# Thirteen one-column copies instead of one at the head of VectorE's program

### What does this kernel compute?

```python
def xattn(up, down, Wq, Wk, Wv, Wskip):            # up (32, 64, 512), down (32, 64, 128)
    q = einsum('oc,bcn->bon', Wq, up)
    k = einsum('oc,bcm->bom', Wk, down)
    v = einsum('oc,bcm->bom', Wv, down)
    attention = softmax(einsum('bcn,bcm->bnm', q, k) / sqrt(64), axis=-1)
    return einsum('oc,bcn->bon', Wskip, up) + einsum('bnm,bcm->bcn', attention, v)

def ffn(x, A, B, Wr):                              # 64 experts, top 16, rank 16
    xf = x.reshape(-1, 512)
    top_vals, top_idx = top_k(xf @ Wr.T, 16)
    G = zeros((2048, 64)).at[arange(2048)[:, None], top_idx].set(softmax(top_vals))
    h = einsum('nd,krd->nkr', xf, A)
    return 2.0 * einsum('nkr,kdr->nd', h * G[:, :, None], B).reshape(x.shape)

x = x + tanh(g_xattn) * xattn(_layernorm(x), ctx, Wq, Wk, Wv, Wskip)
x = x + tanh(g_ffn) * ffn(_layernorm(x), A, B, Wr)
```

### What does the change do?

The buffer `copied_zero` gets thirteen columns instead of one, and VectorE copies the constant zero into each of them, one copy each, instead of into its only one.

```diff
+COLUMNS_COPIED = 13
...
-    copied_zero = sb("copied_zero", [P, 1])
+    copied_zero = sb("copied_zero", [P, COLUMNS_COPIED])
...
             nc.vector.memset(g_bd[:], 0.0).then_inc(zeroed, 1)
-            nc.vector.tensor_copy(copied_zero[:], nc.const_aps.tensor(0.0, (P, 1), F32))
+            for n in range(COLUMNS_COPIED):
+                nc.vector.tensor_copy(copied_zero[:, n:n + 1], nc.const_aps.tensor(0.0, (P, 1), F32))
```

### Where does the old version spend its time?

How to read it: one execution, slowest core, us unless ns; L and a number is a source line. 1 busy time by engine, 2 the same in 40 slices (tenths; PEclk the granted TensorE clock), 3 DMA queues, 4 the chain that set the end, 5 groups by cost and what they waited for, 6 DMA issues and landing times.

```text
span 47.6 us, 1190 instructions; the slowest of 8 cores (47.0 to 47.6 us)
## 1 busy us (share of the span) xinstructions
PE 42.9 (90%) x335; PEld 37.1 (78%) x335; DVE 28.3 (60%) x93; ACT 27.3 (57%) x78; POOL 19.1 (40%) x30
## 2 busy tenths in 40 slices
PE   0997999999995999999999999999999999999700
PEld 0995779887864554779999999999888889999600
DVE  0200733899687595695898996899998506030120
ACT  0093133499999999659999999699943000000000
POOL 2300040022958678055289999402999000000000
PEclk9999999999999999999999999999999999999999
DMA  0079579899999999830000000000000000332003
GB/s 0 5 217 285 153 123 199 262 375 365 324 299 334 330 320 310 348 131 0 0 0 0 0 0 14 0 0 0 0 0 7 0 0 14 116 111 91 19 4 106
DMA packets 3031, 5.79 MB, mean 122 GB/s; under 512 B 336, under 2 KB 1872, under 8 KB 3024
## 3 DMA queue, kind: packets, MB, share of 16 engines
q1 hardware_dynamic: 2592, 5.31, 35.1%
q10 hardware_dynamic: 432, 0.39, 3.6%
HBM read 5.18 MB, written 0.52 MB: 120 GB/s over the span
## 4 chain that ended last, share of the span: by engine, by line
PE 77%; DMA 7%; DVE 5%; issue 3%; DVEq 0%
PE bank L854 8%; PE bank L868 8%; PE bank L859 8%; PE bank L716 8%; PE bank L715 8%; PE bank L714 8%; DMA qkc_sb<-qkc 7%; PE bank L797 5%; PE bank L893 5%; PE bank L734 4%; PE bank L748 2%; PE bank L760 2%; PE bank L908 2%; PE bank L824 2%; PE bank L806 2%
## 5 line engine op out<-in xcount | busy, mean ns | idle before, releaser
L893 PE MATMUL bank<-const-bfloat16-1.0 128*128 128x128 bf16 x67 | 6.7, 269 | 1.1 <-PEq L32 1.1
L716 PE MATMUL bank<-b_hi,hgt_lo 128*128 128x256 f32 (+1 forms) x24 | 7.6, 316 | 0.0
L714 PE MATMUL bank<-b_hi,hgt_hi 128*128 128x256 f32 (+1 forms) x24 | 7.6, 316 | 0.0
L715 PE MATMUL bank<-b_lo,hgt_hi 128*128 128x256 f32 (+1 forms) x24 | 7.6, 316 | 0.0
L893 PEld LDWEIGHTS bank<-const-bfloat16-1.0 128*128 128x128 bf16 x67 | 5.7, 123 | 1.6 <-issue 1.4
L350 ACT ACTIVATE prob<-bank,minus_max 128x128 f32<-128x128 f32 x16 | 5.2, 404 | 1.5 <-DVE minus_max L512 1.5
L643 DVE TENSOR_TENSOR result<-bank,signed_x 128x256 f32<-128x256 f32 x4 | 1.7, 425 | 6.3 <-PE bank L716 6.2
L291 POOL TENSOR_TENSOR a_lo<-a_raw,a_hi 128x512 fp32r<-128x512 f32 x4 | 5.0, 1290 | 0.0
L295 POOL TENSOR_TENSOR b_lo<-b_raw,b_hi 128x512 fp32r<-128x512 f32 x3 | 3.8, 1298 | 2.7 <-ACT b_hi L344 2.7
L715 PEld LDWEIGHTS bank<-b_lo,hgt_hi 128*128 128x128 f32 x24 | 4.5, 188 | 0.4
L716 PEld LDWEIGHTS bank<-b_hi,hgt_lo 128*128 128x128 f32 x24 | 4.5, 188 | 0.4
(11 more groups left out here) (103 smaller groups left out, 84.4 us busy)
## 6 DMA issues: line engine op xcount, KB each, us to landing
b_raw<-b SPq DMA_DIRECT2D x4, 512.0 KB, 12.7
a_raw<-a SPq DMA_DIRECT2D x3, 512.0 KB, 9.5
a_raw<-a SPq DMA_DIRECT2D x2, 256.0 KB, 6.8
out<-result SPq DMA_DIRECT2D x4, 128.0 KB, 1.9
x_sb<-x ACTq DMA_DIRECT2D x3, 128.0 KB, 3.6
vs_sb<-vs SPq DMA_DIRECT2D x1, 129.0 KB, 5.5
qkc_sb<-qkc SPq DMA_DIRECT2D x1, 128.0 KB, 3.3
x_sb<-x SPq DMA_DIRECT2D x1, 128.0 KB, 4.5
```

Source lines behind the costliest of these rows:

```text
L714: nc.tensor.matmul(dst, hi_l, hi_r, start=start, stop=False)
L715: nc.tensor.matmul(dst, hi_l, lo_r, start=False, stop=False)
L716: return nc.tensor.matmul(dst, lo_l, hi_r, start=False, stop=stop)
L893: nc.tensor.matmul(unused[:, 0:P], ones, ones, start=True, stop=True)
```

### How fast was the old version?

| what | before |
|---|---|
| median of 3 runs | 49.3 us (49.29 to 49.47) |
| the profiled execution's own time | 49.14 us |
| its span on the slowest core, and on all cores | 47.6 us; 47.0 to 47.6 us |
| granted TensorE clock | 0.999 to 1.000 of full speed on all cores |
| busy: TensorE, VectorE, ScalarE, GpSimd | 42.9, 28.3, 27.3, 19.1 us |
| the chain that ended last, by engine | TensorE 77%, DMA 7%, VectorE 5%, issue 3% |

### What happened to the run time?

Run time went up by 0.63%.

| what | before | after |
|---|---|---|
| median of all runs, 22 each | 49.44 us | 49.58 us |
| ratio to before | | 1.0063, 95% interval 1.0034 to 1.0091 |
| the profiled execution: time, span of the slowest core | 49.14, 47.6 us | 49.46, 47.9 us |
| granted TensorE clock, all cores | 0.999 to 1.000 | 0.994 to 1.000 |

The ratio leaves out the executions of a second, slower state that both kernels fall into, so it is not the quotient of the medians above it. It makes the change slower by 0.0063 x 49.44 = 0.31 us (0.17 to 0.45 us).

What follows compares the result with a forecast made beforehand. Where the change acts, the prediction took VectorE to be bounded by x's transfer, with the end set by a chain through qkc's landing and TensorE. The copies fit in idle time, adding 0 us: 49.3 us, range 48.9 to 49.7 us.

Steps and rivals of the forecast that it cites:

- The copies' own time: VectorE's start: twelve added copies of 0.10 us each, 1.2 us in all, end near 2.7 us, leaving about 2.0 us idle.
- an idle stretch of 3.18 us: VectorE, from 1.48 us until a half of x lands and the statistics start at 4.66 us.
- The sum on the path, 0 us: Path that sets the end: VectorE still waits for the same transfer; later stages see the same data at the same time.
- by up to 48 bytes: Buffers allocated behind the widened one may move this far; no separate time was given for it.
- Placement as loads of instructions: VectorE's later instructions move back by twelve, so instruction loads of about 1.0 us each may meet other work.
- an instruction load of 1.0 us on the chain: A load or its wait meets VectorE's tightly coupled middle instead of idle time: 50.3 us; slower by over 0.5%: 0.23.
- take a wait off the chain: The same instruction shift could remove a load's wait, place unknown, no size given; faster by over 0.5%: 0.22.
- The likeliest time and the range: Whole kernel: 49.3 us, range 48.9 to 49.7 us.
- the likeliest case: Whole kernel: no change, 49.3 us, with a chance of 0.55 for within 0.5%.

### Why was the prediction wrong?

- **The main cause.** The change is slower by 0.63% because the wider buffer moves `hgt` (the gated hidden values) and `xft` (the normalized x) by 32 bytes against `b` and `a`, the other operands of their products, and TensorE's products then follow each other more slowly. With the wider buffer and a single copy the kernel took 1.0095 times as long; with the thirteen copies and no buffer moved, 0.9956 times; with every buffer moved together, 0.9984 (0.9930 to 1.0037), no change. The last 48 products, with `b`, stepped by 113.4 ns before and by 118.7 ns on most cores after, which gives 0.25 us, and moving only `hgt` and the result buffers gave steps of 117.3 to 118.7 ns too. The products with `a` took 12.82 us instead of 12.68 us; that `xft` does this is less directly shown, as no run moved it alone, and the 0.14 us is of two executions, while the stage varied from 12.50 to 12.78 us with `xft` at its old distance.
- **The copies' own time: right.** The forecast had twelve more copies of 0.10 us end in an idle stretch of 3.18 us. They overlapped: all thirteen took 0.82 us, 2.16 us of idle time remained, and x's transfer still ended it.
- **The sum on the path, 0 us: the step that failed.** "On the path that sets the end the sum is 0 us" held for the copies and for what VectorE waits for. But TensorE is busy for 90% of the span, and the change reaches its operands through the allocation: the stages behind saw the same data, at other addresses. The forecast saw the buffers move, "by up to 48 bytes" (it is 32, as each buffer takes a multiple of 32 bytes), and gave the move no price of its own. The price is 0.14 + 0.26 = 0.40 us over the two stages of large products, of which 0.18 us came back in the attention.
- **Placement as loads of instructions: not what happened.** The way forecast to a slower kernel was an instruction load of 1.0 us on the chain, 50.3 us in all. The traces of before and after show no such wait. The forecast also said that the shift of VectorE's instructions could take a wait off the chain, without knowing one, and something of that kind happened: with thirteen copies VectorE's gap of 0.34 us ahead of its first copy of `prob_t` (the attention weights, transposed) shrank to 0.06 us, and the attention's first product came 0.18 us sooner. The gap stayed in each of the three variants with one copy and was gone in each with thirteen, wherever the buffers lay. It is not a visible instruction load: in the kernel before, the first packet of the queues that carry instructions comes at 15.97 us or later on all eight cores, behind the gap. Whether the number of instructions ahead or the time that they take removes it was not tried, and what the gap is stays open.
- **The likeliest time and the range.** 49.3 us was forecast from three executions of the kernel before, and 49.58 us was measured, beside 49.44 us for before in the same set. It lies inside 48.9 to 49.7 us because the loss is small and partly offset by the gain in the attention, not because the forecast had either of them: the ratio of 1.0063 (1.0034 to 1.0091) is a loss, where "no change" was the likeliest case.

The Trainium skill ("TensorE: Matmul & The Clock Gate", section "Step-by-step: what each phase is for") says that TensorE has two independent read ports of SBUF, one for the streaming operand and one for the weights, so that loading the next weights takes no read bandwidth from the running product. By that alone the distance between the two operands would not be expected to matter, and here it did: with one operand moved by 32 bytes the step rose from 113.4 to about 118.7 ns, and with both moved it was 113.4 ns again on most cores. That the two reads meet in the memory would explain this, but it is only argued: no run here shows the reads themselves.

### What carries over to other kernels?

Allocate scratch last, or hold its old place, so that a change of instructions is not also a change of addresses: here the kernel with the thirteen copies alone took 0.9956 times as long as before, and the copies became a loss only by the move. Where a profile shows the same order, shapes and clock but another step between products, compare the addresses first, and on several cores: with no buffer moved, one core of eight still showed a step of 117.8 ns.

### What did the runs show of the hardware that had not been expected?

- Products of 256 columns, each with a fresh load of 128 weights, at the full granted clock, do not have one step. In the kernel before they repeat at 113.4 ns or near 117.8 ns, each held over many products, and both occur in one execution: on core 1 the last 48 products have the first, and long stretches of the products with `a` the second. The step mostly changes where other work comes between the products.
- The distance between the operands decides which steps occur. In the three kernels in which `hgt` keeps its distance from `b`, the last 48 products stepped by 113.4 to 113.6 ns on 22 of 24 cores and by 117.8 ns on two. In the four with 32 or 64 bytes more, the mean step was 117.3 to 118.7 ns on all 32 cores, and an uneven one: on core 1 of the kernel after, single steps from 116 to 122 ns follow each other in a repeating order.
- It is not a matter of the place within 64 bytes: with the move of 64 bytes the last 48 products stepped by 118.7 ns, and the products with `a` took 12.96 us, the longest of all.
- A gap of 0.34 us on VectorE that the profile put down to TensorE's transposes vanished when twelve one-column copies stood 12 us earlier in VectorE's program, with the transposes at the same time (13.43 and 13.44 us on core 1). Without the twelve further copies it was there on every core, wherever the buffers lay.
